# A decoder block on one Trainium2 core: where GpSimd builds its late one-hot rows, and when expert outputs are loaded back and added

### What is the reference?

```python
# x, ctx: (16, 128, 256) f32; 2048 tokens, 8 experts, top 2
x = layernorm(x + attn(x))           # rotor memory: cumsum of v * exp(i t f), then Wo
x = layernorm(x + xattn(x, ctx))     # decayed cross-attention
# mixture of experts
probs = softmax(einsum('nh,eh->ne', xt, router_w))
scores, expert_idx = top_k(probs, 2); scores /= scores.sum(-1)
h = einsum('nh,ehd->end', xt, up_proj)
hidden = silu(h[..., :D]) * h[..., D:]
out = einsum('ne,enh->nh', gate, einsum('end,edh->enh', hidden, down_proj))
x = layernorm(x + out)
```

### What was edited?

GpSimd makes its four late rows between its gathers of tiles 5 and 6, ahead of the tile loop. SyncE loads pairs 0, 1 and 2 in halves (256 KB), each as soon as one more tile has been scattered, and before the wait for the last gather that all loads stood behind. GpSimd adds pairs 0 to 4 in steps 35 to 39 of the tile loop, ahead of that step's scatter, and pairs 5 and 6 after it; VectorE, which added pairs 5, 6 and 7, adds pair 7 alone. VectorE's statistics of pairs 0 to 3 move to steps 37 to 40. The scales and roots go in three batches (pairs 0-3, 4-6, 7) in place of four, and the second half of pair 5 is normalized by VectorE and stored apart.

```diff
-BY_DVE = 6
+BY_DVE = 5
+IN_HALVES = 3
@@ sync
+            for j in range(IN_HALVES):
+                for q in range(2):
+                    wait_for_tiles(FIRST_DONE + 2 * j + q)
+                    sp.dma_start(y_all[:, j, q, :, :].rearrange("p c d -> p (c d)"),
+                                 y_pairs[j][:, q * TOPK * D:(q + 1) * TOPK * D]).then_inc(y_back[j], 16)
             sp.wait_ge(xs_ok[(TILES - 1) % HELD], 16 * len(range((TILES - 1) % HELD, TILES, HELD)))
-            wait_for_tiles(FIRST_DONE)
-            for j in range(EB // 2):
+            for j in range(IN_HALVES, EB // 2):
                 load_pair(j)
@@ vector, late_routing(k)
+                if k == TILES - 2:
+                    pair_stats(0)
+                if k == TILES - 1:
+                    pair_stats(1)
                 if k == TILES:
-                    pair_stats(0)
-                if k == TILES + 1:
-                    pair_stats(1)
+                    pair_stats(2)
                     pair_moments(0)
                     pair_moments(1)
+                if k == TILES + 1:
+                    pair_stats(3)
+                    pair_moments(2)
+                    pair_moments(3)
@@ vector, after the tile loop
-            add_on_vector(5)
-            pair_scales(0, 2)
-            add_on_vector(6)
-            pair_stats(2)
-            pair_stats(3)
-            pair_moments(2)
-            pair_moments(3)
+            pair_scales(0, 4)
             pair_stats(4)
-            pair_scales(2, 4)
             pair_moments(4)
             pair_stats(5)
+            pair_moments(5)
             pair_stats(6)
-            pair_moments(5)
             pair_moments(6)
             pair_scales(4, 7)
-            add_on_vector(7)
+            second_half(5)
+            second_half(6)
+            dve.wait_ge(y_back[7], 16)
+            nc.vector.tensor_tensor(res[:, 7, :, :], y_all[:, 7, :, 0, :], y_all[:, 7, :, 1, :], ALU.add).then_inc(r3_ok, 1)
             pair_stats(7)
             pair_moments(7)
-            second_half(6)
             pair_scales(7, 8)
             second_half(7)
@@ scalar, after the tile loop
-            pair_roots(0, 2)
+            pair_roots(0, 4)
...
@@ gpsimd
             def add_pair(j):
-                pool.wait_ge(y_back[j], 16)
+                pool.wait_ge(y_back[j], 32 if j < IN_HALVES else 16)
...
-            for k in range(AHEAD):
+            for k in range(6):
+                gather(k)
+            pool.wait_ge(row_no_ok, 2)
+            for n in POOL_LATE:
+                make_row(n)
+            for k in range(6, AHEAD):
                 gather(k)
@@ gpsimd, tile(k)
+                if TILES - 4 <= k < TILES + 1:
+                    add_pair(k - TILES + 4)
                 if has(-2):
...
-                if 4 <= k < 4 + len(POOL_LATE):
-                    if k == 4:
-                        pool.wait_ge(row_no_ok, 2)
-                    make_row(POOL_LATE[k - 4])
-                if TILES - 3 <= k < TILES - 1:
-                    add_pair(k - TILES + 3)
 
             tile_pipeline(tile)
 
-            for j in range(2, 5):
+            for j in range(5, PAIRS - 1):
                 add_pair(j)
```

More of the change, by code:

```diff
@@ L307, in decoder_block @@
         off_ok, row_hot3_ok, tile_is_ok = sem("off_ok"), sem("row_hot3_ok"), sem("tile_is_ok")
-        added_ok = sem("added_ok")
         second_ok, first_row_ok, rank_ok = sem("second_ok"), sem("first_row_ok"), sem("rank_ok")
@@ L1289, in late_routing @@
                     targets(inv_l, late, 2)
+                if k == TILES - 2:
+                    pair_stats(0)
+                if k == TILES - 1:
+                    pair_stats(1)
                 if k == TILES:
-                    pair_stats(0)
-                if k == TILES + 1:
-                    pair_stats(1)
+                    pair_stats(2)
                     pair_moments(0)
                     pair_moments(1)
+                if k == TILES + 1:
+                    pair_stats(3)
+                    pair_moments(2)
+                    pair_moments(3)
             def pair_stats(j):
[L1298 to L1301, removed]
+                dve.wait_ge(r3_ok, j + 1)
                 for q in range(2):
@@ L1353, in second_half @@
                                         ALU.subtract, ALU.mult).then_inc(res2_ok, 1)
-            def add_on_vector(j):
-                dve.wait_ge(y_back[j], 16)
-                nc.vector.tensor_tensor(res[:, j, :, :], y_all[:, j, :, 0, :], y_all[:, j, :, 1, :], ALU.add).then_inc(added_ok, 1)
-            add_on_vector(5)
-            pair_scales(0, 2)
-            add_on_vector(6)
-            pair_stats(2)
-            pair_stats(3)
-            pair_moments(2)
-            pair_moments(3)
+            pair_scales(0, 4)
             pair_stats(4)
-            pair_scales(2, 4)
             pair_moments(4)
             pair_stats(5)
+            pair_moments(5)
             pair_stats(6)
-            pair_moments(5)
             pair_moments(6)
             pair_scales(4, 7)
-            add_on_vector(7)
+            second_half(5)
+            second_half(6)
+            dve.wait_ge(y_back[7], 16)
+            nc.vector.tensor_tensor(res[:, 7, :, :], y_all[:, 7, :, 0, :], y_all[:, 7, :, 1, :], ALU.add).then_inc(r3_ok, 1)
             pair_stats(7)
             pair_moments(7)
-            second_half(6)
             pair_scales(7, 8)
@@ L1543, in pair_rows @@
                                          scale=rs3[:, j, q:q + 1], bias=shift3[:, j, q:q + 1]).then_inc(res_ok, 1)
-            pair_roots(0, 2)
+            pair_roots(0, 4)
             act.wait_ge(shift3_ok, 1)
-            pair_rows(0, 2)
-            pair_rows(1, 2)
-            pair_roots(2, 4)
+            for j in range(4):
+                pair_rows(j, 2)
+            pair_roots(4, 7)
             act.wait_ge(shift3_ok, 2)
[L1551 to L1554, removed]
             pair_rows(4, 2)
-            pair_rows(5, 2)
+            pair_rows(5, 1)
             pair_rows(6, 1)
             pair_roots(7, 8)
-            act.wait_ge(shift3_ok, 4)
+            act.wait_ge(shift3_ok, 3)
             pair_rows(7, 1)
```

### What did one profiled run look like?

The page is one execution under the profiler, slowest core; times in us unless marked ns, Lnnn a source line. Parts: engine busy times, 40 slices in busy tenths (PEclk is TensorE's granted clock), DMA queues, the critical chain, the costliest instruction groups (busy, mean ns, idle before and its releaser), DMA issues.

```text
span 238.0 us, 4790 instructions
## 1 busy us (share of the span) xinstructions
PE 202.7 (85%) x1352; PEld 178.7 (75%) x1352; DVE 167.0 (70%) x530; ACT 111.7 (47%) x283; POOL 149.4 (63%) x138
## 2 busy tenths in 40 slices
PE   7857989999999989987999699999999999995000
PEld 6846879989989878975788488888888888884000
DVE  3965589998899978963888457656656656656583
ACT  3260425435254426913878235545545555534174
POOL 0445587586785860847378647777777777748700
PEclk9997999999999999997999979999999999999655
DMA  6973256676665401303223213323333332468556
GB/s 212 391 281 136 88 169 227 223 220 206 232 188 207 99 0 45 95 17 99 86 71 88 68 44 91 112 91 109 99 106 97 100 110 77 96 201 302 190 193 215
DMA packets 18841, 33.80 MB, mean 142 GB/s; under 512 B 5662, under 2 KB 10018, under 8 KB 18818
## 3 DMA queue, kind: packets, MB, share of 16 engines
q1 hardware_dynamic: 14930, 23.90, 30.2%
q0 software_dynamic: 3744, 9.35, 13.5%
q10 hardware_dynamic: 144, 0.26, 0.5%
HBM read 25.09 MB, written 9.33 MB: 145 GB/s over the span
## 4 chain that ended last, share of the span: by engine, by line
PE 56%; DVE 14%; DMA 9%; POOL 8%; issue 6%; ACT 5%; DVEq 0%; ACTq 0%; POOLq 0%; SPq 0%
PE p_c L747 9%; PE p_v L747 7%; PE p_y L549 6%; PE p_v L492 4%; POOL y_dram L1654 3%; PE p_y L775 3%; POOL keep L1631 3%; PE p_s L534 3%; DMA keep<-x_dram,gather_idx 3%; PE p_s L747 3%; DMA y_dram<-keep,scatter_idx 3%; PE p_a L747 2%; PE p_c L509 2%; ACT space L1542 2%; PE p_a L565 2%
## 5 line engine op out<-in xcount | busy, mean ns | idle before, releaser
L1654 POOL DMA_INDIRECT y_dram<-keep,scatter_idx x39 | 39.4, 1010 | 19.7 <-issue 10.1
L1631 POOL DMA_INDIRECT keep<-x_dram,gather_idx x39 | 38.4, 984 | 14.3 <-issue 10.1
L747 PE MATMUL p_c<-w_hi,parts 128*128 x104 | 34.7, 414 | 0.0
L1507 ACT ACTIVATE parts<-p_y 128x256 fp32r<-128x256 f32 x39 | 14.8, 381 | 23.2 <-PE p_y L775 23.2
L1321 DVE TENSOR_TENSOR cs<-p_c,cs 128x256 f32<-128x256 f32 x26 | 11.0, 425 | 20.3 <-ACT cs L1519 20.2
L1591 POOL TENSOR_TENSOR w_lo<-keep,w_hi 128x1536 f32 (+1 forms) x7 | 24.1, 3442 | 0.0
L747 PEld LDWEIGHTS p_c<-w_hi,parts 128*128 128x128 f32 x104 | 17.6, 189 | 2.3
L747 PE MATMUL p_v<-w_hi,parts 128*128 x52 | 19.2, 452 | 0.0
L1519 ACT ACTIVATE cs<-p_c 128x256 f32<-128x256 f32 x26 | 10.0, 386 | 18.3 <-PE p_c L747 18.3
L1314 DVE TENSOR_TENSOR parts<-p_y,parts 128x256 fp32r<-128x256 f32 x39 | 16.5, 422 | 2.8 <-ACT parts L1507 2.7
L775 PE MATMUL p_y<-const,keep 128*128 128x128 f32 x78 | 15.7, 284 | 2.3 <-DVE parts L1314 1.5
(11 more groups left out here) (294 smaller groups left out, 536.1 us busy)
## 6 DMA issues: line engine op xcount, KB each, us to landing
keep<-in_weights SPq DMA_DIRECT2D x8, 768.0 KB, 4.5
space<-y_dram SPq DMA_DIRECT2D x8, 512.0 KB, 5.1
space<-in_xT SPq DMA_DIRECT2D x8, 256.0 KB, 3.2
keep<-in_x SPq DMA_DIRECT2D x8, 256.0 KB, 2.9
space<-in_ctxT SPq DMA_DIRECT2D x8, 256.0 KB, 3.3
space<-in_ctxt SPq DMA_DIRECT2D x8, 256.0 KB, 3.3
x_dram<-x SPq DMA_DIRECT2D x8, 256.0 KB, 3.6
out<-space SPq DMA_DIRECT2D x6, 256.0 KB, 2.5
```

What stands on the lines that cost most here:

```text
L747: last = nc.tensor.matmul(dst, lhs[:, k, :], w[:].rearrange("p e n -> p (e n)")[:, bass.ds(start + col + k * width, width)], start=(n == 0 ...
L1507: nc.scalar.activation(xs_hi[s], p_xt, ACT.Copy).then_inc(xhi_ok, 1)
L1631: nc.gpsimd.indirect_dma_start(xs[k % HELD], None, x2_dram, bass.IndirectOffsetOnAxis(ap=gather_idx[:, k:k + 1], axis=0)).then_inc(xs_ok[k ...
L1654: nc.gpsimd.indirect_dma_start(y_dram, bass.IndirectOffsetOnAxis(ap=scatter_idx[:, k - 2:k - 1], axis=0), xs[s][:, 0:D], None, bounds_chec ...
```

### How fast was the old version?

| what | value |
|---|---|
| median of three runs | 238.09 us |
| the profiled execution: its own time, its span | 239.76 us, 238.0 us |
| PE (TensorE matmul) busy | 202.7 us, 85% |
| DVE (VectorE) busy | 167.0 us, 70% |
| POOL (GpSimd) busy | 149.4 us, 63% |
| ACT (ScalarE) busy | 111.7 us, 47% |
| 39 scatters on POOL (L1654) | 39.4 us, 1010 ns each |
| 39 gathers on POOL (L1631) | 38.4 us, 984 ns each |
| one late row on POOL (L1618), from the timeline | 0.81 us |

### What was predicted before the run?

The prediction took TensorE's late-inverse wait with the clock fall after it, and VectorE's list at the end, to bind. From 238.1 us: less 4.0 (rows) and 5.4 (tail), plus 0.7 (stores) and 0.7 (half loads), gives 230.1, range 227.5 to 234.

### Faster or slower?

Run time went down by 2.9%.

The changed kernel takes 231.38 us (median of four, 230.2 to 231.58; a fifth run took 232.34) where the kernel before takes 238.18 us on the same chip (one more run of it put the median there from 238.09); the ratio is 0.9705, 95% interval 0.964 to 0.977, which is 7.0 us less (5.5 to 8.6).

A forecast was written before the change was run, and what follows sets the result against it.

The forecast's parts named there:

- the 4.0 put on them: Late inverse and next tile: moving GpSimd's four late rows ahead of gather 6 saves 4.0 us, reaching the end.
- 0.7 us was charged: Last gathers: six half loads running among them were put at 0.7 us of added time.
- the 0.7 us kept for crowding stores: Tail: stores crowding behind the late load of pair 7 may take back 0.7 us of the 5.4 gained.
- some smaller terms: Late inverse and after: 0.2 us of waits and about 0.7 us in transposes and restart.
- nothing on the path would pay for the rows' new place: Ahead of gather 6: four rows of 0.81 us cost the path nothing, its tile being needed some 8 us later.
- 10.5 us from the last tile's result to VectorE's last shift: Tail: scatter, adds, statistics and scales end at about 10.5 us, 5.4 less than the 15.9 before.
- not 2.4: Tail: GpSimd's last scatter was to end 2.4 us after the last tile's result.
- not 4.9: Tail: the adds of pairs 5 and 6 were to end 4.9 us after the last tile's result.
- VectorE's list the whole path before: Tail before the change: VectorE's adds, statistics and scales are the path from 218.69 to 234.60, 15.9 us.
- The way to a slower kernel: Last six tiles: half loads delay gathers, TensorE pauses at lower clock, over 10 us, about 240 us; slower by over 2%: 0.03.

### Why was the prediction right, and where a step of it missed?

It said 230.1 us, from 227.5 to 234; measured are 231.38. The whole change takes 2.9% off, and two causes were separated by kernels that had only one of them: the new order at the end (early loads, moved adds and statistics, fewer batches) alone gives 4.6 us (ratio 0.9807), the late rows alone 2.7 us (0.9888). The sum came out close in part by luck: the rows gave 1.3 us less than the 4.0 put on them, the early loads cost nothing where 0.7 us was charged, and the 0.7 us kept for crowding stores was nearly used up (0.6 us) by another wait.

**The main cause is that GpSimd takes over VectorE's adds and, with pairs 0 to 2 loaded early, is done with them no later than before.** In the kernel before, GpSimd's last add ended 18.5 us behind the start of the last gather, and the kernel 13.5 us behind that add, in which VectorE had the rest of one add, two more adds and the statistics of six pairs to do: 32.0 us. In the changed kernel the last add ends 18.5 us behind it too, though GpSimd makes seven and not five, and the rest takes 8.5 us: 27.0 us. With the same adds and statistics but no early loads, the first add started 7.2 us behind the last gather and not 2.3, the last ended 23.3 us behind it, the rest took 8.5 us again, and the stretch 31.8 us; that kernel took 235.24 us, beside 239.14 before. So the moved work takes 5.0 us off what follows GpSimd's last add, and the 4.9 us by which the early loads let GpSimd begin sooner pay for what it adds to GpSimd's list, which is full from its first add on. These sizes are those of the traces; by the ratios (0.9705 and 0.9817) the early loads are worth 2.7 us, and the intervals overlap a little. The 8.5 us behind GpSimd's add of pair 6 stood in every kernel with the new order: 219.88 to 228.4 in the changed one, and 8.5 us too with the late rows put back and with pair 4 added behind the last scatter. Not shown is what the early loads would give with the adds and statistics left where they were, nor what adds, statistics and batches are worth one by one; no kernel had them apart.

**Late rows: the size was right where the wait was, and a cost elsewhere was missed.** GpSimd's four late rows moved ahead of the tile loop, so that TensorE no longer waits for the last of them in the late inverse. The prediction put 4.0 us on it: the wait of 1.9 us, 1.15 us in the up matmuls that ran at the lower clock, and some smaller terms. The traces have 4.06 us between the up matmuls of tile 8 and those of tile 9. That the clock fell because of the pause is shown: with products of constants in the pause the granted clock stayed at 1.00 in both kernels that had them, and with eight of them the up matmuls behind it took 1.45 in place of 2.56 us; both traces that had the pause unfilled show the fall (2.56 and 2.52 us). The Trainium skill, page "TensorE: Matmul & The Clock Gate", section on the HAM clock gate, describes these two levels and lets recent activity choose between them; the trace agrees, with the pause of 1.90 us ahead of the fall. The step that failed is that nothing on the path would pay for the rows' new place. The prediction looked at whether gather 6 would still be in time (it was) and not at what the rows run beside: five VectorE operations took 1.69 us in place of 1.05, and TensorE's wait behind them grew from 0.51 to 1.16 us. With 0.65 us paid there, 3.4 us are left; at the last gather the traces have 3.1 us (99.6 us from the first gather with the rows put back, 96.6 in the changed kernel), and the ratio 2.7. The Trainium skill, page "SBUF — State Buffer", section "Who interferes with whom", has the rule that a VectorE instruction with two SBUF inputs contends with a GpSimd instruction that reads SBUF; the rows agree, the longest of the five operations taking 0.52 us beside the rows and 0.25 us beside the gathers of the kernel before.

**Tail: the sum was right, the engine was not.** The prediction counted 10.5 us from the last tile's result to VectorE's last shift (the last term of pair 7's normalization), with 0.7 us in hand for stores that crowd, down VectorE's list. Measured are 11.1 us (213.94 to 225.01), against 15.9 before. But GpSimd's last scatter ends 3.4 us behind that result and not 2.4, and its adds at 5.9 and not 4.9: five adds and five scatters stand ahead of its last scatter, and it works through them without a pause, late against TensorE. VectorE waits 2.02 us for it. The 0.6 us above 10.5, near the 0.7 kept in hand, came from this and not from stores: from the last shift to the end it is 3.4 us in both kernels, so the stores cost nothing more. Nor was VectorE's list the whole path before, as the prediction read it: VectorE stood 3.19 us for the load of pair 5, and GpSimd too was adding until 224.47, well into the last 20 us.

**Half loads: 0.7 us was charged and nothing was paid.** Pairs 0 to 2 are loaded in six halves among the last gathers. The last gather lands in 3.7 to 4.0 us with and without them, and TensorE starts the last transposes 4.06 us behind its start (before: 3.97). The way to a slower kernel, with TensorE at the lower clock in the last tiles, did not open: from 140 us to the end of its work the clock stayed at 1.00.

That the profiled executions differ by 9.6 us and the medians by 6.8 has a part that is seen: in the trace of before the clock was low for tile 0's up matmuls, worth some 1.5 us on the way to the last gather, and in that of after it was not. This came in two of eight traces, about 3 us ahead of the first instruction that the change moves, and is taken to belong to no part of it. TensorE's waits ahead of it are alike in all eight (0.42 to 0.49 us, then 1.02), so the same short waits can leave the clock up or bring it down; why is not shown.

### What carries over to other kernels?

When an engine takes over work from another, add up its whole list from where it first has something to do, and not the last items alone: where it was full here, a new order of one add and the scatters was worth nothing, and an earlier start (earlier loads) moved its end. A small wait of TensorE can cost more than its length, where the clock falls behind it; read the durations of the next matmuls before pricing it. Before an operation of GpSimd is moved, look at which VectorE operations it will then run beside.

### What was not expected of the hardware?

A pause of 1.90 us on TensorE was followed by a stretch at a mean granted clock of 0.72 (136 to 142 us), and eight products of constants (1.88 us) in it kept the clock at 1.00. Six loads of 256 KB among the last gathers did not lengthen the last gather's landing (3.66 us with, 3.96 without). Four late rows on GpSimd stretched five small VectorE operations from 1.05 to 1.69 us. The same kind of slowing stood already in the kernel before: the add of the two halves of a pair (128x512) took VectorE 2.21 us beside GpSimd's adds and 0.68 us alone.
